# Attention inside a fused layer: a new order of TensorE's work within a head

## The diff under test

TensorE's order within a head is written out in two new functions, `head_start` and `head_rest`, in place of `quarter` for heads 0 to 6. The number of matmuls stays. Before, a head's order was: columns 0 and 1, chunk 2 of the next head's rows, the last product of the head before, columns 2, chunk 3, columns 3, and so on in quarters; chunk 7 came between columns 10 and 11, chunk 0 of the head behind the next between columns 13 and 14, and its chunk 1 at the end. Now chunk 3 comes between columns 2 and 3, chunk 7 between columns 10 and 11, chunks 0, 1 and 2 of the head behind the next after columns 14, after columns 15 and at the end. Product 3 of the head before comes after columns 3, products 0 and 1 after chunk 5 and after columns 11. ScalarE's `save_pv` moves from before exponential 2 to before exponential 4, and product 0 waits for five exponentials. Chunk 2 of head 1 is computed ahead of head 0's `maxima_to_rows`. The last head keeps `quarter`.

```diff
@@ -491,7 +491,7 @@
 
             def attend(i, s, first=False, last=False):
                 for b in range(NKB):
-                    if b == 2 and not first:
+                    if b == 4 and not first:
                         save_pv(i - 1)
                     if b == NKB - 1 and not last:
                         take_maxima(i + 1, (s + 1) % SLOTS)
@@ -1037,7 +1037,7 @@
 
             def product(i, s, grp):
 
-                pe.wait_ge(probs, i * NKB + 4 * grp + 4)
+                pe.wait_ge(probs, i * NKB + (4 * grp + 4 if grp else 5))
                 if grp == 0:
                     pe.wait_ge(vslot_ready, i + 1)
 
@@ -1047,35 +1047,63 @@
                                      start=grp == 0, stop=grp == 3, tile_position=(0, 32 * j))
                 last.then_inc(pv_groups, 1)
 
-            def quarter(i, s, grp, turns=None, ahead=True, maxima=True, filler=None):
-
-
-                n, c = (i + 1, 2 * grp + 2) if grp < 3 else (i + 2, 0)
-                slot = (s + (1 if grp < 3 else 2)) % SLOTS
-                first = isinstance(i, int) and i == 0
-                columns(i, s, 4 * grp, first)
-                columns(i, s, 4 * grp + 1, first)
+            def head_start(i, s, first=False, ahead=True):
+
+                columns(i, s, 0, first)
+                columns(i, s, 1, first)
+                columns(i, s, 2, first)
                 if ahead:
-                    if grp == 3:
-                        pe.wait_ge(ld_kq[slot], turns)
-                    rows(n, slot, c)
+                    rows(i + 1, (s + 1) % SLOTS, 3)
+                columns(i, s, 3, first)
+                if not first:
+                    product(i - 1, (s + 2) % SLOTS, 3)
+
+            def head_rest(i, s, turns=None):
+
+                after = (s + 1) % SLOTS
+                columns(i, s, 4)
+                columns(i, s, 5)
+                rows(i + 1, after, 4)
+                columns(i, s, 6)
+                rows(i + 1, after, 5)
+                product(i, s, 0)
+                columns(i, s, 7)
+                columns(i, s, 8)
+                rows(i + 1, after, 6)
+                columns(i, s, 9)
+                columns(i, s, 10)
+                rows(i + 1, after, 7)
+                columns(i, s, 11)
+                product(i, s, 1)
+                columns(i, s, 12)
+                columns(i, s, 13)
+                columns(i, s, 14)
+                if turns is not None:
+                    pe.wait_ge(ld_kq[(s + 2) % SLOTS], turns)
+                    rows(i + 2, (s + 2) % SLOTS, 0)
+                columns(i, s, 15)
+                if turns is not None:
+                    rows(i + 2, (s + 2) % SLOTS, 1)
+                pe.wait_ge(probs, i * NKB + 14)
+                maxima_to_rows(i + 1, s)
+                product(i, s, 2)
+                if turns is not None:
+                    rows(i + 2, (s + 2) % SLOTS, 2)
+
+            def quarter(i, s, grp, filler=None):
+
+                columns(i, s, 4 * grp)
+                columns(i, s, 4 * grp + 1)
                 if grp in (1, 2):
                     product(i, s, grp - 1)
-                elif grp == 0 and not first:
+                elif grp == 0:
                     product(i - 1, (s + 2) % SLOTS, 3)
                 if filler is not None:
                     filler(0)
-                columns(i, s, 4 * grp + 2, first)
-                if ahead and grp < 3:
-                    rows(n, slot, c + 1)
-                columns(i, s, 4 * grp + 3, first)
-                if grp == 3 and maxima:
-                    pe.wait_ge(probs, i * NKB + 14)
-                    maxima_to_rows(i + 1, s)
+                columns(i, s, 4 * grp + 2)
+                columns(i, s, 4 * grp + 3)
                 if grp == 3:
                     product(i, s, 2)
-                if ahead and grp == 3:
-                    rows(n, slot, c + 1)
 
             pe.wait_ge(const_set, 7)
             n_v = 0
@@ -1095,19 +1123,18 @@
             pe.wait_ge(ld_kq[1], KQ_LOADS)
             rows(1, 1, 0)
             rows(1, 1, 1)
+            rows(1, 1, 2)
             pe.wait_ge(ident_set, 1)
             pe.wait_ge(v_copied, 4)
             maxima_to_rows(0, SLOTS - 1)
-            quarter(0, 0, 0)
+            head_start(0, 0, first=True)
             with pe.Fori(0, 2) as t:
                 for u in range(3):
                     turns = t * KQ_LOADS + (KQ_LOADS * ((u + 2) // SLOTS + 1)
                                             - (KQ_LOADS - KQ_REST) * ((u + 2) % SLOTS == 0))
-                    for grp in range(1, 4):
-                        quarter(t * 3 + u, u, grp, turns)
-                    quarter(t * 3 + (u + 1), (u + 1) % SLOTS, 0)
-            for grp in range(1, 4):
-                quarter(KVH - 2, (KVH - 2) % SLOTS, grp, ahead=grp < 3)
+                    head_rest(t * 3 + u, u, turns)
+                    head_start(t * 3 + (u + 1), (u + 1) % SLOTS)
+            head_rest(KVH - 2, (KVH - 2) % SLOTS)
 
             def combine(f, js):
 
@@ -1150,16 +1177,16 @@
 
             i, s = KVH - 1, (KVH - 1) % SLOTS
             pe.wait_ge(row_maxed, 8 * KVH)
-            quarter(i, s, 0, ahead=False)
+            quarter(i, s, 0)
             combine(0, (0, 1, 2, 3))
-            quarter(i, s, 1, ahead=False)
+            quarter(i, s, 1)
             combine(1, (0, 1, 2))
             by_token(0, P)
-            quarter(i, s, 2, ahead=False)
+            quarter(i, s, 2)
             by_feature(0, (0, 1))
             by_token(1, 96)
             pe.wait_ge(ld_woa, 16)
-            quarter(i, s, 3, ahead=False, maxima=False, filler=project_attention)
+            quarter(i, s, 3, filler=project_attention)
             by_feature(1, (2,))
             product(i, s, 3)
             project_attention(1)
```

## The program it belongs to

```python
def _L0_xattn_ref(query, key, value, Wq, Wk, Wv, Wo):   # query: 128 tokens, key = value: 2048 tokens
    q = (query @ Wq).reshape(b, sq, 32, 16).transpose(0, 2, 1, 3)
    k = (key @ Wk).reshape(b, sk, 8, 16).transpose(0, 2, 1, 3)
    v = (value @ Wv).reshape(b, sk, 8, 16).transpose(0, 2, 1, 3)
    k = jnp.repeat(k, 4, axis=1)
    v = jnp.repeat(v, 4, axis=1)
    scores = jnp.einsum('bhqd,bhkd->bhqk', q, k) * 16 ** (-0.5)
    probs = jax.nn.softmax(scores, axis=-1)
    out = jnp.einsum('bhqk,bhkd->bhqd', probs, v)
    return out.transpose(0, 2, 1, 3).reshape(b, sq, 512) @ Wo
...
x = x + _L0_xattn_ref(_layernorm(x), ctx, ctx, Wq, Wk, Wv, Wo)
x = x + _L0_attn_ref(_layernorm(x), ...)   # Mamba2
x = x + _L0_ffn_ref(_layernorm(x), ...)    # experts
```

## Baseline

| what | before |
|---|---|
| median of 3 runs | 401.26 us (400.78 to 403.62) |
| the profiled execution's own time | 399.59 us |
| span of its profile | 397.8 us |
| TensorE matmul busy | 384.5 us (97%) |
| VectorE busy | 284.6 us (72%) |
| ScalarE busy | 280.2 us (70%) |
| chain that ended last, share of TensorE | 84% |
| row matmuls (line 1012) x128 | 38.1 us busy |
| column matmuls (line 1035) x128 | 40.7 us busy |
| product matmuls (line 1046) x256 | 35.2 us busy |
| row maxima on VectorE (line 688) x64 | 76.6 us busy |
| exponentials on ScalarE (line 501) x128 | 68.7 us busy |

### Profiler output for the unedited kernel

How to read it: one execution, slowest core, us unless ns; L and a number is a source line. 1 busy time by engine, 2 the same in 40 slices (tenths; PEclk the granted TensorE clock), 3 DMA queues, 4 the chain that set the end, 5 groups by cost and what they waited for, 6 DMA issues and landing times.

```text
span 397.8 us, 7889 instructions
## 1 busy us (share of the span) xinstructions
PE 384.5 (97%) x2704; PEld 277.0 (70%) x2704; DVE 284.6 (72%) x588; ACT 280.2 (70%) x491; POOL 105.4 (27%) x76
## 2 busy tenths in 40 slices
PE   7999999999999999999999999999999999999996
PEld 2668522222222238998999898998989999886686
DVE  1658687887887135996874868677595875977995
ACT  1240587777877733668987888798787978989822
POOL 1600100000000000003735646264553735741000
PEclk9999999999999999999999999999999999999999
DMA  8813499874440000696596776858767696190000
GB/s 288 351 31 58 76 368 330 273 251 139 130 139 0 1 2 0 222 339 241 203 354 250 237 281 234 309 211 315 294 234 248 217 367 231 37 386 0 2 0 26
DMA packets 12156, 76.30 MB, mean 192 GB/s; under 512 B 3832, under 2 KB 5240, under 8 KB 7144
## 3 DMA queue, kind: packets, MB, share of 16 engines
q1 hardware_dynamic: 12136, 76.04, 54.0%
HBM read 71.74 MB, written 0.36 MB: 181 GB/s over the span
## 4 chain that ended last, share of the span: by engine, by line
PE 84%; DVE 6%; DMA 3%; issue 2%; ACT 2%; SPq 2%; POOL 0%; ACTq 0%; POOLq 0%
PE ps L1188 31%; PE ps L1216 11%; PE ps L1046 7%; PE ps L1323 5%; PE ps L1012 5%; PE ps L1035 5%; PE ps L1281 4%; PE ps L1000 4%; PE ps L967 3%; DMA arena_a<-in_ctx 2%; PE ps L1230 2%; PE ps L1267 2%; SPq L289 2%; DVE small L688 2%; DMA arena_b<-arena_b 1%
## 5 line engine op out<-in xcount | busy, mean ns | idle before, releaser
L688 DVE TENSOR_REDUCE small<-ps 128x1 f32<-128x1024 f32 x64 | 76.6, 1222 | 17.8 <-PE ps L1012 15.8
L431 POOL TENSOR_TENSOR wo_low<-wo,wo_high 128x1024 fp32r<-128x1024 f32 x30 | 70.9, 2385 | 37.1 <-ACT wo_high L549 21.6
L501 ACT ACTIVATE arena_a<-ps 128x512 f32<-128x512 f32 x128 | 68.7, 601 | 16.3 <-PE ps L1035 15.3
L1188 PE MATMUL ps<-xT,wg 128*128 128x128 f32 x576 | 67.1, 275 | 0.0
L1188 PEld LDWEIGHTS ps<-xT,wg 128*128 128x128 f32 x576 | 65.7, 192 | 0.0
L1188 PE MATMUL ps<-xT,wx 128*128 128x128 f32 x512 | 59.2, 277 | 0.0
L1188 PEld LDWEIGHTS ps<-xT,wx 128*128 128x128 f32 x512 | 57.8, 192 | 1.2 <-issue 1.2
L776 DVE SCALAR_TENSOR_TENSOR arena_b<-ps,cpar,arena_b 128x127 f32<-128x127 f32 (+2 forms) x168 | 44.3, 340 | 2.8 <-ACT arena_b L525 2.3
L1035 PE MATMUL ps<-arena_b 98*128 98x512 bf16 x128 | 40.7, 382 | 2.4 <-ACT arena_b L483 0.7
L549 ACT ACTIVATE wo_high<-wo 128x1024 fp32r<-128x1024 f32 x32 | 31.9, 1044 | 14.4 <-DMA wo<-in_wout 14.4
L1035 PEld LDWEIGHTS ps<-arena_b 98*128 98x128 bf16 x128 | 11.9, 96 | 43.2 <-ACT arena_a L501 29.3
(11 more groups left out here) (161 smaller groups left out, 595.5 us busy)
## 6 DMA issues: line engine op xcount, KB each, us to landing
wx<-in_wx SPq DMA_DIRECT2D x8, 2048.0 KB, 7.7
wg<-in_wg SPq DMA_DIRECT2D x8, 2048.0 KB, 7.8
wo<-in_wout SPq DMA_DIRECT2D x8, 2048.0 KB, 7.7
we<-in_we SPq DMA_DIRECT2D x8, 1024.0 KB, 9.8
arena_a<-in_ctx SPq DMA_DIRECT2D x3, 1024.0 KB, 12.1
arena_b<-arena_b SPq DMA_DIRECT2D x42, 64.0 KB, 2.4
wg<-in_wbc SPq DMA_DIRECT2D x1, 2048.0 KB, 12.0
wo<-in_wbc SPq DMA_DIRECT2D x1, 2048.0 KB, 9.5
```

The lines of the kernel that those rows point to most:

```text
L431: pool.tensor_tensor(wo_l[:, 2 * q:2 * q + 2], wo_v[:, 2 * q:2 * q + 2], wo_h[:, 2 * q:2 * q + 2], ALU.subtract).then_inc(wol_ready, 1)
L501: act.activation(pb[:, b % 8], ps[:, score_bank(s, b), :], ACT.Exp, scale=SCALE).then_inc(probs, 1)
L688: dve.tensor_reduce(mx[:, c:c + 1], ps[:, 2 * (c % 2):2 * (c % 2) + 2, :], AX.XY, ALU.max).then_inc(row_maxed, 1)
L1188: last = pe.matmul(ps[:, banks + b // HB, P * (b % HB):P * (b % HB) + P], w[:, b, k], xT[:, k], start=k == 0, stop=k == KC - 1)
```

## Forecast, written ahead of the run

TensorE's stream was taken to nearly bound a head. Heads 0 to 1 lose 0.3 us, heads 2 to 5 gain 2.8, head 6 gains 1.8; less 0.4 for unforeseen waits, 401.3 - 3.9 = 397.4 us, range 395.3 to 400.6.

## Timing with the edit

The kernel now needs 0.51% less time.

The changed kernel took 399.64 us (median of 22 executions, 397.36 to 401.67) against 401.36 us before (22 executions, 399.70 to 404.37). The ratio is 0.9949, 95% interval 0.9929 to 0.9969: by the ratio 2.0 us faster, 1.2 to 2.8 (the two medians by themselves differ by 1.7).

What follows compares the result with a forecast made beforehand.

Steps and rivals of the forecast that it cites:

- with the start +0.3: Heads 0 to 1: the start about 1 us later, partly hidden by head 3's late load, loses about 0.3 us.
- -4.3 + 0.4 = -3.9: Whole kernel: 4.3 us gained over heads 0 to 6, less some 0.4 for unforeseen waits.
- A steady head falls from 12.3 to about 11.6: Heads 2 to 5: TensorE's waits go, its work stays; 0.7 us gained in each, 2.8 in all.
- chunk 7 is reduced before the maxima are wanted: End of a steady head: the new order ends TensorE's wait for maxima, which came at 91.76 us.
- exponentials are ready when columns ask: Columns of a steady head: TensorE no longer waits for exponentials, part of the fall to about 11.6 us.
- Head 0 starts about 1 us later, and the load of head 3 hides part of it: Start: chunk 2 needs head 1's first reduction, ending about 45.0 us; head 3's load, already 0.47 us late, hides part.
- Head 6 saves 1.8 us: Head 6: with no chunks behind it, it falls to ScalarE's pace, about 10.5 us.
- What follows shifts whole: Behind head 6: the rest starts on TensorE's chain and moves earlier by the full 3.9 us.
- The other side, every head paced by its load at 12.2 us: Every head: twelve loads stay slow, chunk 0 paces it, only the late start remains; about 402 us, no separate chance given.

Runs made afterwards that it cites:

- the first four experiments: Changed kernel with head 1's chunk 2 after maxima: 399.38 us; early save: 404.25; early save in last head: 398.72. Kernel before with only row chunks ahead: 401.18.

## Looking back

### Why the prediction was half right

I forecast 397.4 us, 3.9 us below the kernel before; the gain was 2.0 us (ratio 0.9949, interval 0.9929 to 0.9969). The measured 399.64 us lies in the range of 395.3 to 400.6 by the range's width: its centre was 2.2 us too low. The direction and the length of a steady head held; the reason given for that length was half of it, and three smaller terms were missed or mis-sized. Below, a head's length runs from one head's maxima to the next's, and a steady head is one of heads 2 to 5. A chunk is two matmuls for the row maxima of a later head, a column one matmul for ScalarE's exponential, and the save is ScalarE's copy of a head's finished products out of PSUM.

**Main cause.** Every steady head takes 0.65 us less, 11.67 instead of 12.32, because three pauses of TensorE are gone: about 0.3 us at columns 5 for an exponential that stood behind ScalarE's save, about 0.25 at columns 15 for an exponential, and about 0.25 at the head's end for the maxima (estimates from the timeline: three columns in 1.11 us where 0.81 is usual, two in 0.86 where 0.60 is, and 0.57 us from columns 15 to the maxima where it is 0.31 without a wait; the new order itself loses some 0.15). Four such heads give 2.6 us and head 6 another 1.0. Much of these 3.6 us is given back: 1.5 us at the start of head 0, 0.4 us net in heads 0 and 1, where a load comes late, 0.6 us in the last head. With these three losses undone the kernel took 396.62 us, ratio 0.9886 (0.9853 to 0.9918), which is the size of the gain that was forecast and a little more.

The sum at full clock, from the traces of the kernel before and of a variant that differs from the changed kernel in the last head alone, with the changed kernel's own trace for the last head:

| stretch | before, us | changed, us | difference | forecast |
|---|---|---|---|---|
| key projection to head 0's maxima | 33.34 | 34.84 | +1.5 | +1, part of it hidden |
| heads 0 and 1 | 23.03 | 23.40 | +0.4 | with the start +0.3 |
| heads 2 to 5 | 49.29 | 46.69 | -2.6 | -2.8 |
| head 6 | 12.37 | 11.40 | -1.0 | -1.8 |
| last head to the `wdt` projection | 23.64 | 24.22 | +0.6 | 0 |
| sum | 141.67 | 140.55 | -1.1 | -4.3 + 0.4 = -3.9 |

The sum falls just short of the measured interval (1.2 to 2.8 us). From the `wdt` projection on both kernels take 245.5 us. Ahead of the first stretch TensorE waits for a context load, and resumed at 10.45 to 12.12 us in seven of the eight traces; with one trace of each kernel the missing 0.9 us can't be placed.

**A steady head falls from 12.3 to about 11.6: right.** It took 11.67. The reason given, that chunk 7 is reduced before the maxima are wanted, was half of it. With the row chunks moved ahead alone the maxima were ready 1.7 us early and a head still took 12.24 us, the kernel 401.18 us (ratio 1.000). With the new order but ScalarE's save in its old place a head took 12.83 us, the kernel 404.25 us (ratio 1.0072): the save waited 1.12 us for product 3, and columns 5 waited for exponentials, 0.99 us between matmuls. The forecast also said that "exponentials are ready when columns ask"; the moved save is what makes that true. The pause at the head's end had two causes that ended within 0.1 us of each other, exponential 13 at about 91.6 and the maxima at 91.68, and the trace named one.

**Head 0 starts about 1 us later, and the load of head 3 hides part of it: mis-sized, and the hiding was wrong.** The start is 1.5 us later. TensorE stands for head 1's first reduction (1.38 us between weight loads, 0.89 between matmuls) before a chunk that nothing wants yet, and then computes that chunk. I took the end of head 3's load as fixed in time. It is fixed to the end of head 0, which starts it: with a later head 0 it starts at 56.62 and not 54.57, and lands 12 us later, while the new order asks for it a little earlier in the head. So head 1 took 12.99 us, more than the 12.45 before, and not less. About 2 us of those 12 come from what stands ahead of the load: 2 MB of weights that are wanted 100 us later were started 3.4 us before it. With them moved away the twelve transfers landed in 1.8 to 2.3 us each (medians) where they had taken 4.7 to 6.9, and head 1 took 11.67 us. The Trainium skill ("DMA: Bandwidth & Descriptors", "Queues, rings and completion order") says that SyncE and ScalarE each have one ring on each of the 16 DMA engines and that descriptors are consumed there in order. The landing times agree with that, but no run here separates order in a ring from sharing of the DMA engines.

**Head 6 saves 1.8 us: too much.** It saved 1.0. The forecast counted three row chunks less; between its maxima and those of head 7 head 6 has six chunks where a steady head has eight, because chunk 2 of head 7 comes right behind head 6's maxima. Two chunks less are 0.9 us, which would give 10.8 us. It took 11.4, because TensorE then catches up with ScalarE at the head's end and stands for an exponential at columns 15. The timeline of the changed kernel:

```profile
128.63 0.82 PE L1035 MATMUL ps<-arena_b 98*128 98x512 bf16 x3
129.78 0.39 PE L1035 MATMUL ps<-arena_b 98*128 98x512 bf16 x1 [0.34 <-ACT arena_a L501]
```

ScalarE was busy 9.28 us of this head. It idles while TensorE computes chunks and products (0.49, 0.74 and 0.57 us before its groups of exponentials), as it does in a steady head.

**What follows shifts whole: right for the Mamba block, wrong for the last head.** The save before exponential 4 suits heads with row chunks between columns and products. The last head has none: its product 0 stood for exponential 4, 0.55 us more than usual, and the stretch grew by 0.58 us. With the early save in that head alone 0.54 us came back.

**The other side, every head paced by its load at 12.2 us: did not come.** Only the load right behind the 2 MB was late by over a microsecond; heads 3 to 5 took 11.67 us.

**Undoing one loss alone showed little.** With the chunk moved behind the maxima alone, TensorE reached the load of head 3 earlier and waited 1.56 us for it; 399.38 us. With the 2 MB moved alone it was 398.71 us. With both and the last head's save it was 396.62 us; the same sum of stretches then gives 138.1 us, 3.6 less than before, against 4.6 measured (3.3 to 5.9). The losses lie in a row on the same chain, and a wait for a load fills up with what is saved ahead of it.

### What to carry to other kernels

When one engine waits at a point for a result, look when the other results that the same point needs became ready: where a second one ended within 0.1 us, as here, removing the first wait alone brought 0.08 us a head of 0.65, and the change had to move both. A new steady order of a loop should be checked at its first and its last turn by themselves; here 2.1 us of 3.6 were lost there, by a chunk computed before the work it should have stood behind and by a save placed for neighbours that the last turn lacks. And where a loop is sped up, the loads that it starts are wanted sooner: look what large transfer was started ahead of them.

### What the runs showed of the hardware

Two pauses of TensorE within 3 us (1.38 and 0.87 us between weight loads, 0.89 and 0.68 between matmuls) were followed in one execution of the changed kernel by 6.8 us of half clock (0.43 us for a matmul of 512 columns), and in a variant with the same pauses (398.72 us) by none. Of the changed kernel's 22 executions 8 had a mean granted clock of 0.996 or less, with a median of 400.4 us, and the other 14 one of 398.9 us. That the pauses cause it was not shown, and the runs speak against the longer one as the sole cause: the kernel before, without it, has such executions too, 5 of the 29 that stood beside the first four experiments, and so has the changed kernel with chunk 2 moved behind the maxima, 3 of 12. The kernel with all three losses undone had none in its 6.
